# A graph network's edge matrix with a column per target node instead of twelve per edge tile

## What was changed

- **The matrix.** It has one column per target node now. A tile of it is the (at most 128) edges of `KN` = 5 consecutive target nodes instead of 128 consecutive edges, so its one-hot is 98 blocks times 5 = 490 columns wide, and nothing overlaps. 2000 such tiles (50 pairs of 40 tiles, 200 nodes each) give 10000 nodes. Two tiles go to ScalarE in one copy of 980 columns; the ring to it is three deep, that of `code_oh` eight.
- **gin1** multiplies each 200 columns from the staged copy in SBUF, for 9800 nodes, and reads nothing back; the store to `counts_d` moves from ScalarE's queue to SyncE's (2.5 MB each, 50 times).
- **The split.** Nodes from the matrix: 9800, 8400, 10000, 10000. Gathered tiles: 384, 576, 352, 352. The tile in which the border lies has its nodes below the border pushed out of the window (`cut_off`).
- **gin2, gcn1, gcn2** read pieces of 400 nodes (2 x 2200 bytes in each partition, six places instead of two or three) and add 400 columns at once.
- **Setup.** The edges of the 5-node tiles have to be found: 16 counting instructions over 1360 columns on VectorE, 16 indirect DMAs, two passes over 2048 columns, 32 indirect DMAs, eight passes over 2048 columns, 32 transposes on TensorE with 8 copies on ScalarE. The test of pairs takes 14 passes instead of 10. The turn of `x` starts from `xn` without a copy, before the test.
- All loops of these four passes are written out as straight code.

```diff
-DT = 1040
-DENSE = {"gin1": 416, "gin2": 640, "gcn1": DT, "gcn2": DT}
-UNIT = {"gin1": 32, "gin2": 40, "gcn1": 40, "gcn2": 40}
-NEAR_TURNS = {"gin1": 13, "gin2": 8, "gcn1": 13, "gcn2": 13}
-UPT = 2
-PIECES = {"gin1": 2, "gin2": 2, "gcn1": 3, "gcn2": 3}
-STEPS = 10
-GIN1_HALVES = 6
+KN = 5
+KSTEP = 2
+PAIR = 40
+PN = PAIR * KN
+PAIRS = 50
+KT = PAIRS * PAIR
+KCOLS = KT // P + 1
+KC = NT * KN
+NCH = 9
+HIS = 11
+ROWB = NCH * HIS * PN
+CHB = HIS * PN
+NEAR_HALVES = {"gin1": 24, "gin2": 36, "gcn1": 22, "gcn2": 22}
+DENSE = {p: ET - G * n for p, n in NEAR_HALVES.items()}
+DENSE_NODES = {"gin1": 9800, "gin2": 8400, "gcn1": PAIRS * PN, "gcn2": PAIRS * PN}
+UNIT = 2
+UN = UNIT * PN
+UNITS = {"gin1": DENSE_NODES["gin1"] // PN, "gin2": DENSE_NODES["gin2"] // UN, "gcn1": DENSE_NODES["gcn1"] // UN,
+         "gcn2": DENSE_NODES["gcn2"] // UN}
+CUT = 48
+SEEN = max(DENSE.values()) + CUT
+PIECES = 6
+CODE_RING = 8
+STEPS = PAIR // KSTEP
+DENSE_FROM = 3
+TURN_K = 2 * PAIR
...
+            def store_pairs():
+
+                with sp.Fori(0, PAIRS // 2) as i:
+                    for h in range(2):
+                        j = 2 * i + h
+                        sp.wait_ge(evicted.sem, evicted.done("gin1", STEPS * j + (STEPS - 1)))
+                        sp.dma_start(counts_d[bass.ds(j, 1), :, :, :].rearrange("g c p n -> p (g c) n"),
+                                     staged_out[:, h, :].rearrange("p (c n) -> p c n", c=NCH)).then_inc(counts_out[h], 16)
...
+            for c in range(KCOLS):
+                pool.indirect_dma_start(
+                    out=dst_rows[:, c, :], out_offset=None, in_=single_dst,
+                    in_offset=bass.IndirectOffsetOnAxis(ap=tile_edge[:, c:c + 1], axis=0),
+                ).then_inc(dst_rows_in, 16)
+            hold(pool, "pool", edges_known, 2)
+            for c in range(KCOLS):
+                for to, single, at_ in ((edge_src, single_src, first_edge), (edge_dst, single_dst, first_ext)):
+                    pool.indirect_dma_start(
+                        out=to[:, c, :], out_offset=None, in_=single,
+                        in_offset=bass.IndirectOffsetOnAxis(ap=at_[:, c:c + 1], axis=0),
+                    ).then_inc(edges_in, 16)
...
+            def build_counts(n, b, step, ring):
 
                 if b % SUB == 0:
-                    hold(pe, "pe", lo_made.sem, lo_made.done("gin1", n // SUB))
-                hold(pe, "pe", code_made.sem, code_made.done("gin1", n))
-                pe.wait_ge(evicted.sem, evicted.done("gin1", n - 2))
-                for q in range(3):
-                    w = CODES // 3
-                    last = nc.tensor.matmul(ps[:, 3 * (b % 2) + q, 0:w], lo_oh[:, (b // SUB) % 2, b % SUB, :],
-                                            code_oh[:, b % 4, q * w:(q + 1) * w], start=True, stop=True)
-                last.then_inc(built.sem, 1)
-
-            def piece_product(p, c, r, landed, sides):
-
-                groups = UNIT[p] // OCT
+                    hold(pe, "pe", lo_made.sem, lo_made.done("gin1", n // SUB if isinstance(n, int) else step * KSTEP // SUB))
+                for q in range(KSTEP):
+                    hold(pe, "pe", code_made.sem, code_made.done("gin1", n + q))
+                    if q == 0:
+                        pe.wait_ge(evicted.sem, evicted.done("gin1", step - 3))
+                    nc.tensor.matmul(ps[:, 2 * ring + q, 0:KC], lo_oh[:, (b // SUB) % 2, (b + q) % SUB, :],
+                                     code_oh[:, (b + q) % CODE_RING, :], start=True, stop=True).then_inc(built.sem, 1)
...
+                def dense(j, h, e):
+
+                    blocks_ = dense_blocks(e)
+                    if e == DENSE_FROM:
+                        hold(pe, "pe", evicted.sem, evicted.done(p, STEPS * j + (STEPS - 1)))
+                        hold(pe, "pe", unit_added.sem, unit_added.done(p, j - 2))
+                        pe.sem_inc(asked_pe, 1)
+                    for t in blocks_:
+                        last = nc.tensor.matmul(ps[0:SPLIT1, 7, 256 * h:256 * h + PN], parts1[:, t, 0:SPLIT1],
+                                                staged_counts[:, h, t * PN:(t + 1) * PN], start=(t == 0),
+                                                stop=(t == NT - 1))
+                    if e == STEPS - 1:
+                        last.then_inc(pair_used.sem, 1)
...
+                    for x in range(2):
+                        for e in range(STEPS):
+                            f = STEPS * x + e
+                            build_counts(TURN_K * turn + KSTEP * f, KSTEP * f, 2 * STEPS * turn + f,
+                                         (2 * STEPS * phase + f) % 3)
+                            if k is not None and f in NEAR_AT:
+                                near(k, y, NEAR_AT.index(f), i)
+                            if k is not None or x == 1:
+                                dense(2 * turn + (x - 1), 1 - x, e)
...
+            def evict_counts():
+
+                def turn_(turn):
+
+                    for x in range(2):
+                        out_ = staged_counts[:, x, 0:NT * PN].rearrange("p (m q w) -> p q m w", q=PAIR, w=KN)
+                        for e in range(STEPS):
+                            f = STEPS * x + e
+                            ring = (2 * STEPS * turn + f) % 3
+                            if e == 0:
+                                hold(act, "act", counts_out[x], 16 * turn + 16)
+                                hold(act, "act", pair_used.sem, pair_used.done("gin1", 2 * turn + (x - 2)))
+                            act.wait_ge(built.sem, built.done("gin1", TURN_K * turn + (KSTEP * f + KSTEP - 1)))
+                            nc.scalar.activation(out_[:, KSTEP * e:KSTEP * (e + 1), :, :],
+                                                 ps[:, 2 * ring:2 * ring + KSTEP, 0:KC].rearrange("p q (m w) -> p q m w", w=KN),
+                                                 ACT.Copy, saturate=False).then_inc(evicted.sem, 1)
...
+                for c in range(UNITS[p] * NCH):
+                    (u, ch), r = divmod(c, NCH), c % PIECES
+                    if ch == 0:
+                        hold(pe, "pe", unit_added.sem, unit_added.done(p, u - 4))
+                    piece_product(p, ch, r, c // PIECES + 1 + pieces_before(p, r), sides, u % 4)
+                    for k, s in subs_after(p, c):
+                        if s == 0:
+                            hold(pe, "pe", onehot_ready.sem, onehot_ready.done(p, k))
+                            hold(pe, "pe", gathered[p][k % ring], (k // ring + 1) * (16 * G))
+                        near_sums(p, k, k % 3, s, lambda q: rows(p, k % ring)[:, s * SUB + q, 0:acc_rows(p)])
...
+                    hold(dve, "dve", pair_used.sem, pair_used.done(p, j))
+                    to = acc[0:SPLIT1, bass.ds(j * PN, PN)]
+                    v.tensor_tensor(to, to, ps[0:SPLIT1, 7, 256 * h:256 * h + PN], ALU.add).then_inc(unit_added.sem, 1)
```

More of the change, by code:

```diff
@@ L88 @@
 EPS = 1e-5
-DIST = 10
+DIST = 14
+PAIR_RING = 8
 MOST_CLOSE = 5
-CHECKED = DT * P // ET
+CHECKED = -(-SEEN * P // ET)
+FAR_OFF = 1024.0
 assert ET * P >= E and NT % BT == 0 and BLOCKS % 2 == 0 and ET % P == 0 and HALVES * G == ET
 def ring_of(p, close):
-    return 3 if close and p in ("gin1", "gcn1", "gcn2") else RING
+    return 3 if close and p == "gin1" else RING
 def chunk_halves(q):
@@ L528, in moment_place, with sums_place, subs_after, dense_blocks @@
             return ps[:, (t // 2) % SUB, at_:at_ + K12 * TW]
-        def sums_bank(p, s):
-            return 6 if p == "gin1" else 6 + s % 2
+        def sums_place(p, s):
+            return (6, 64 * (s % 2)) if p == "gin1" else (6 + s % 2, 0)
         def oh_near(p):
             return oh_near1 if p == "gin1" else oh_near2
-        def oh_slot(p, j):
-            return j % (3 if p in ("gcn1", "gcn2") else 2)
-        def near_plan(p):
-            hpt = near_halves(p) // NEAR_TURNS[p]
-            steps, left = [], [(j, s) for j in range(hpt) for s in range(SUBS)]
-            for c in range(UPT * NCH):
-                upto = (c + 1) * hpt * SUBS // (UPT * NCH)
-                steps.append((divmod(c, NCH), [left.pop(0) for _ in range(upto - (hpt * SUBS - len(left)))]))
-            return hpt, steps
+        def subs_after(p, c):
+            total, chunks = near_halves(p) * SUBS, (UNITS[p] - 1) * NCH
+            first, last = (max(n - NCH, 0) * total // chunks for n in (c, c + 1))
+            return [divmod(m, SUBS) for m in range(first, last)]
+        def dense_blocks(e):
+            n = STEPS - DENSE_FROM
+            return range(NT * (e - DENSE_FROM) // n, NT * (e - DENSE_FROM + 1) // n) if e >= DENSE_FROM else range(0)
         def hold(eng, name, s, value):
@@ L805, in half @@
                         ).then_inc(quarter_in[r][t // SUB] if p in SPLINE else gathered[p][r], 16)
-                if close and p not in ("gin1", "gin2"):
+                if close and p == "gin1":
+                    hold(pool, "pool", near_idx_in, 16)
```

(8 more changed lines are left out.)

555 lines of the change are left out of this document (264 added, 291 removed).

## The computation

```
def _gin_conv(x, src, dst, W_a, b_a, W_b, b_b):
    agg = jax.ops.segment_sum(x[src], dst, num_segments=N)
    h = agg + x
    h = jax.nn.relu(h @ W_a + b_a)
    return h @ W_b + b_b
h = jax.nn.relu(_gin_conv(x, src, dst, W1, b1, W2, b2))      # gin1
out = _gin_conv(h, src, dst, W3, b3, W4, b4)                 # gin2
...
for _ in range(2):                                           # gcn1, gcn2
    x = jax.ops.segment_sum(x[src] * norm, dst, num_segments=n)
```

## The kernel as it stood

| | |
|---|---|
| time of three runs, median | 13891.47 us (13890.89 to 13902.91) |
| profiled execution: span, all of it that is given | 13892.9 us |
| setup, up to the first edge work of gin1 | 85 us |
| gin1 edges | 1672 us |
| gin2 edges | 1327 us |
| gcn1, gcn2 edges | 817 and 818 us |
| node steps and tables between them | 371 us |
| all after gcn2 (splines, attention) | 8803 us |

### Its profile

The page is one execution under the profiler, slowest core; times in us unless marked ns, Lnnn a source line. Parts: engine busy times, 40 slices in busy tenths (PEclk is TensorE's granted clock), DMA queues, the critical chain, the costliest instruction groups (busy, mean ns, idle before and its releaser), DMA issues.

```text
span 13892.9 us, 190634 instructions
## 1 busy us (share of the span) xinstructions
PE 8563.9 (62%) x45374; PEld 5687.6 (41%) x45374; DVE 7277.8 (52%) x21844; ACT 2041.8 (15%) x1668; POOL 9883.4 (71%) x10259
## 2 busy tenths in 40 slices
PE   5666667776877866666667666667666660033315
PEld 2333323333444445545445545545455540032305
DVE  5555522223333366666666666666666661245637
ACT  5666710000000001111111111111111110000000
POOL 7777747775767757777767777767777765777772
PEclk8887868888989977778878887778778775566657
DMA  4544523344767730000010000010000002122212
GB/s 122 154 143 145 150 70 102 103 107 115 215 181 215 214 75 13 13 13 13 13 16 13 13 13 13 13 16 13 13 13 13 13 12 38 32 57 57 57 39 47
DMA packets 1111612, 930.87 MB, mean 67 GB/s; under 512 B 312738, under 2 KB 1066308, under 8 KB 1111061
## 3 DMA queue, kind: packets, MB, share of 16 engines
q10 hardware_dynamic: 641040, 670.91, 15.8%
q0 software_dynamic: 325632, 190.97, 8.8%
q1 hardware_dynamic: 144518, 64.66, 2.1%
HBM read 718.69 MB, written 207.12 MB: 67 GB/s over the span
## 4 chain that ended last, share of the span: by engine, by line
POOL 62%; issue 22%; PE 7%; DVE 4%; ACT 2%; DVEq 1%; DMA 1%; ACTq 0%; SPq 0%; POOLq 0%
POOL work L802 62%; PE ps L910 2%; PE ps L925 2%; ACT nodes L1289 2%; DVEq L1740 1%; PE ps L1111 1%; PE ps L898 1%; PE ps L1028 0%; DVE big L1750 0%; DVE big L1823 0%; DVE nodes L1762 0%; PE ps L1122 0%; PE ps L1139 0%; DVE nodes L1758 0%; ACTq L1413 0%
## 5 line engine op out<-in xcount | busy, mean ns | idle before, releaser
L802 POOL DMA_INDIRECT work<-tab_sp,nodes x4992 | 4725.1, 947 | 1735.6 <-issue 1520.1
L1006 PE MATMUL ps<-work 128*128 128x192 f32 x9984 | 2671.8, 411 | 1905.9 <-DVE work L1672 1850.4
L1006 PEld LDWEIGHTS ps<-work 128*128 128x128 f32 x9984 | 1992.9, 232 | 2482.0 <-issue 1440.7
L1921 DVE TENSOR_TENSOR work<-work,ps 128x192 f32 x4992 | 1748.3, 350 | 719.9 <-PE ps L1006 372.6
L802 POOL DMA_INDIRECT work<-tab_att,nodes x1664 | 1603.9, 964 | 628.3 <-issue 628.3
L991 PE MATMUL ps<-work,wk 128*32 128x144 f32 x10080 | 1760.9, 327 | 2.3 <-DVE work L1921 2.3
L925 PE MATMUL ps<-nodes,work 128*96 128x480 fp8e4 (+1 forms) x6664 | 1613.9, 400 | 64.7 <-DVEq L1872 59.2
L802 POOL DMA_INDIRECT work<-in_x,idx x1248 | 1302.8, 1044 | 416.8 <-issue 375.5
L1750 DVE TENSOR_TENSOR big<-big,ps 33x12 f32 (+2 forms) x3520 | 554.8, 158 | 1939.5 <-PE ps L898 1214.5
L1672 DVE TENSOR_TENSOR work<-work,ps 128x512 f32<-128x512 f32 x1248 | 856.0, 686 | 1333.5 <-DMA work<-tab_sp,nodes 1317.9
L1331 ACT ACTIVATE work<-zero 128x2496 f32<-128x2496 f32 x318 | 725.4, 2282 | 5453.1 <-PE ps L991 5448.4
(11 more groups left out here) (241 smaller groups left out, 6117.1 us busy)
## 6 DMA issues: line engine op xcount, KB each, us to landing
nodes<-counts_d ACTq DMA_DIRECT2D x612, 660.0 KB
counts_d<-nodes ACTq DMA_DIRECT2D x130, 1188.0 KB
work<-tab_sp,nodes POOLq DMA_INDIRECT x4992, 2.4
work<-counts_d ACTq DMA_DIRECT2D x117, 528.0 KB
work<-edge_rows SPq DMA_DIRECT2D x112, 320.0 KB
edge_rows<-work ACTq DMA_DIRECT2D x104, 320.0 KB, 2.2
work<-tab_att,nodes POOLq DMA_INDIRECT x1664
work<-in_x,idx POOLq DMA_INDIRECT x1248
```

The source lines that it names most:

```text
L802: pool.indirect_dma_start(out=rows(p, r)[:, t, 0:ROW[p]], out_offset=None, in_=TABLE[p], in_offset=bass.IndirectOffsetOnAxis(ap=place, axi ...
L1006: last = nc.tensor.matmul(moment_place(t), u0[:, s % 2, t % SUB, :], vb[:, t % AHEAD, :, :].rearrange("p k j -> p (k j)"), start=True, sto ...
L1921: v.tensor_tensor(to, to, got, ALU.add).then_inc(mom_added.sem, 1)
```

## Expected

Four passes were taken as bound by the number of gathered tiles. Setup +65, gin1 -522, gin2 -507 and the gcn passes -635 gave -1599 from 13892.9, so 12295 us; range 12,050 to 12,780.

## Timing with the edit

Run time went down by 12.3%.

The changed kernel takes **12188.26 us** (median of four runs, 12187.0 to 12193.95) against 13891.99 of the kernel before in the same measurement (four runs, 13890.89 to 13902.91): a ratio of 0.8774, 95% interval 0.8762 to 0.8787. The profiled execution takes 12188.56 us, its span is 12186.8.

A forecast was written before the change was run, and what follows sets the result against it.

The forecast's parts named there:

- the line: gin1, ScalarE: a line through the old copies of 1188 and 896 columns, giving 0.87 us for 980 columns.
- a turn of 40 steps: gin1, VectorE: 80 tiles with their one-hots, window adds and other work, put at 40.5 us, 1.01 us a step.
- a clock of 0.92: gin1, also gin2 and gcn: TensorE's granted clock, 84% of the time at 2.4 GHz; gin1 1.08 us a step.
- 6% for coupling: gin1: added for three engines waiting for each other over rings of three and four steps, giving 1.15 us a step.
- the two allowances: gin1: the clock of 0.92 (1.01 to 1.08 us a step) and the 6% for coupling (to 1.15).
- 735 us of products: gin2, TensorE: 4116 products at 0.17, 700 us, and 576 window products at 0.06, 35 us.
- three near limits: gcn passes: TensorE 478 us, POOL 443, loads 443 or 356; said not to add up without loss, so 500 each.
- Rival 1: gin1, gin2, gcn: the clock stays where each pass has it; gin1 1245, gin2 927, gcn 505 us, sum 12,510; chance 0.20.
- Rival 2: gin1: a dearer one-hot on VectorE or copy on ScalarE; step 1.27 or 1.5 us, 12,500 to 12,740; chance 0.20.
- Rival 3: Four passes: TensorE stays at 1.2 GHz because every group is short and waits on a ring; +380, 14,275; chance 0.02.
- rival 4: Four passes: border-node tests fail and the general way is taken, 6656 gathers in place of 3520; 17,900; chance 0.01.

The follow-up runs named there:

- evict_flat: The changed kernel with ScalarE's gin1 copy writing each tile's 490 bytes in one unbroken row (computation changed): gin1 908.1 us, ratio to the kernel before 0.8630.
- evict10: The changed kernel with ScalarE's gin1 copy walking the two tiles inside each five-node block, writing runs of 10 bytes: gin1 931.5 us, ratio to the kernel before 0.8648.
- g2_8800: The changed kernel with gin2 taking 8800 nodes from the matrix instead of 8400 and gathering 512 tiles: ratio to the kernel before 0.8792, gin2 28 us longer.
- g2_8000: The changed kernel with gin2 taking 8000 nodes from the matrix instead of 8400 and gathering 640 tiles: ratio to the kernel before 0.8779, gin2 16 us longer.
- no_low: The changed kernel without the third part's products in gin2 (2058 of 4116 products gone, computation changed): gin2 752.2 us.
- relief_flat: evict_flat with 2 of 98 dense products and one of four 128-column one-hots after the first eight tiles (computation changed): gin1 881.8 us.
- no_dense: The changed kernel with 2 instead of 98 dense products for each group of 200 nodes in gin1 (computation changed): gin1 1098.3 us, against 1101.1.

## Review

### Why the prediction was right

12295 was forecast, 12188 measured, 107 us apart and inside the range. The main part of the mechanism is what the traces show: four passes lose their bound by gathers, and TensorE ends three of them at about 0.17 us a product. In gin1 the engine named was the wrong one, and that its time came within 5% is luck. Step by step:

- **gin1, 1150 forecast, 1101 measured.** The bound engine was named wrongly, and errors of both signs nearly cancelled. VectorE was to be last at 1.01 us a step; ScalarE is, at 1.10, because runs of 5 bytes cost 0.22 us a copy. I had written 0.87 from the line, noted that no row shows runs so short, and chosen 0.89 near the line: that is the step that failed, and the sign I named for it (ScalarE busy throughout) is what the trace shows. VectorE's own step is 0.905 (busy 903 to 906 us in evict_flat and evict10): a window add costs 0.07 between two one-hots, which explains 3 of the 4.3 us that a turn of 40 steps was put too high. TensorE's step is 0.90 instead of 0.86, in part because the window products were mis-sized as in gin2. On the other side stood a clock of 0.92 (measured 0.99) and 6% for coupling, which doesn't exist: with ScalarE busy 1099.4 of 1101.1 us, or in evict_flat with three engines busy at 99%, the rings of three and four steps lose nothing that matters. From the 1010 us of 1.01 a step, the copy made gin1 91 us longer, and the two allowances had added 140.
- **gin2, 820 forecast, 823 measured**, by two errors that cancel: 735 us of products was too low (0.175 us instead of 0.17, and 0.13 us a gathered tile instead of 0.06, because each window product is two records of 0.065: together 795), and the clock of 0.92 too low (0.99 measured). That the two engines cover each other there was right, and g2_8800 and g2_8000 show it from both sides.
- **gcn, 500 each forecast, 471 measured.** From the sum of 478 us I went to 500, 22 us for the loss of three near limits against each other. They lose nothing: TensorE never waits for a load, and half of the bytes changes nothing. The products' sum was 431 at full clock, 468 at 0.92; it is 455, the window products being mis-sized as in gin2, at a clock of 0.99. The DMA share of 0.91 was as forecast (above 0.85).
- **Setup, +65 forecast, +73 measured**: 12 of the 16 indirect DMAs take 1.80 us with their issue instead of the 1.26 of the earlier trace rows, while VectorE's pair passes run, which I had put beside them for nothing. The sixteen with their landing took 29.4 us (forecast 23), the counts 26.8 (25), the 32 further DMAs with their landing 45.3 (43). With the step from the counts to the DMAs the added chain is some 12 us over its terms; what was saved elsewhere is some 4 us more than I took.
- **Rival 1** (the clock stays at 0.83, 0.81 and 0.91; 12,510) is refuted by the windows. My reason for 0.92, that TensorE's waits would go away, fits gin2: give them back, as in no_low, and 0.81 is back. It isn't the whole rule, since in relief_flat TensorE is busy for only 614 of 880 us at a clock of 1.00. The rule of the Trainium skill that spoke against it ("TensorE: Matmul & The Clock Gate", section "A second HAM failure mode: psum-queue depth-cycling") isn't borne out here: gin1 cycles through PSUM buffers all the time, and its clock is 0.99.
- **Rival 2** (a dearer step): right in its second half, for a smaller price (1.10 instead of 1.5 us a copy), wrong in its first: 490 columns run at the rate of 1188. **Rival 3** (TensorE stays at 1.2 GHz) and **rival 4** (the general way) did not occur.

### What to carry to other kernels

When the engine that bound a stage is relieved, cost every engine's step in the new stage from rows, and put doubt where a form stands in no row: here the one form I could not price, a copy in runs of 5 bytes, became the bound in gin1, and turning the order of two loops in its pattern, so that runs are 10 bytes long, gave 170 us back. Don't add a percentage for engines that wait for each other over rings of three steps or more, unless a row shows such a loss: here three engines at 99% lost nothing that matters. And count a small product by its records: the f32 window products leave two records each, which doubled their price.

### What the runs showed of the hardware that was not expected

- ScalarE's copy from PSUM to fp8 in SBUF, 980 columns: 0.88 us unbroken, 0.93 in runs of 10 bytes, 1.10 in runs of 5; reading two PSUM banks in turn, five columns each, is free (881.8 us for 1000 copies either way).
- A VectorE add of 33 x 12 from PSUM costs 0.07 us between two wide one-hots, and 0.26 when such adds follow one another.
- The granted clock can be 1.00 in one loop and 0.81 in another with the same TensorE work a step (relief_flat, 0.88 us a step, and no_dense, 1.10).
- POOL's indirect DMA takes 0.94 us beside VectorE's counts (one input, 1.63 us for 1360 columns), 1.50 beside its pair passes (two inputs), and once 1.64 beside faster one-input instructions (0.87 us for 1361 columns).
